# Score products for the row maximum in two 64-row halves, and another order of TensorE's groups

## What was changed

For the maximum only the three leading products are formed (48 rows). The queries are put twice into `q_max`, in rows 0 to 47 and 64 to 111, and the keys into a new buffer `keys_max`, the first 2048 keys in the lower rows and the last 2048 in the upper ones. The two matmuls of a pair then use one half of the array's rows each, and different PSUM banks. In TensorE's order the first pair of a group moves between the two pairs of shifted tiles, and the weighing moves behind the second pair of shifted tiles, with the second maximum pair behind it. The banks of the shifted tiles and their waits stay as they are.

```diff
+KM_RUNS = [(0, 0, 1), (1, 0, 1), (2, 1, 1)]
+QM_RUNS = [(0, 0, 2), (2, 0, 1)]
+ROWS_MAX = HD * 3
+LANE = 64
+HALF_KEYS = TOK // 2
...
+        keys_max = sb("keys_max", [P, 2, HALF_KEYS], BF16)
...
+                for lane in range(2):
+                    for row, first, n in KM_RUNS:
+                        lo = LANE * lane + row * HD
+                        sp.dma_start(keys_max[lo:lo + n * HD, slot, :],
+                                     k_parts[h, first:first + n, :, lane * HALF_KEYS:(lane + 1) * HALF_KEYS]
+                                     ).then_inc(s_keys[slot], 16)
...
-            def score(u, n, slot, key_slot):
...
-                mm = pe.matmul(ps_max[:, max_slot(u, pair, slot), (n % 2) * 512:(n % 2 + 1) * 512],
-                               q_max[0:ROWS, slot, i * P:(i + 1) * P],
-                               keys[0:ROWS, key_slot, c * 512:(c + 1) * 512], start=True, stop=True)
...
+            def score(u, pair, slot, key_slot):
...
+                for lane in range(2):
+                    lo = LANE * lane
+                    mm = pe.matmul(ps_max[:, max_slot(u, pair, slot), lane * 512:(lane + 1) * 512],
+                                   q_max[lo:lo + ROWS_MAX, slot, i * P:(i + 1) * P],
+                                   keys_max[lo:lo + ROWS_MAX, key_slot, c * 512:(c + 1) * 512],
+                                   start=True, stop=True)
+                mm.then_inc(s_scored, 1)
...
                 for g in range(1, GROUPS + 1):
-                    if g < GROUPS:
-                        for q in range(4):
+                    if g == GROUPS:
+                        next_k = 1 - k if tail == 1 else k
+                        pe.wait_ge(s_q_exp[1 - r], Q_EXP_LOADS * (uses + r + 1))
+                    for q in range(4):
+                        if g < GROUPS:
                             shifted(u, 4 * g + q, r, k)
-                            if q == 1:
-                                if g == 1:
-                                    pe.wait_ge(s_vh, h + 1)
-                                weigh(u, g - 1, k)
-                                if 2 * (g - 1) == TURN:
-                                    finish(u - 1, sum_slot(r), PAIRS * (u + 2) + TURN - 1)
-                    else:
-                        begin(u + 1, 1 - r, 1 - k if tail == 1 else k, uses + r, u, k)
+                        else:
+                            shifted(u + 1, q, 1 - r, next_k)
+                        if q == 1:
+                            if g == 1:
+                                pe.wait_ge(s_q_max[r], Q_MAX_LOADS * (uses + 2))
+                                pe.wait_ge(s_keys[score_k], K_LOADS * score_keys)
+                            if 2 * (g - 1) == TURN:
+                                finish(u - 1, sum_slot(r), PAIRS * (u + 2) + TURN - 1)
+                            score(u + 2, 2 * (g - 1), r, score_k)
                     if g == 1:
-                        pe.wait_ge(s_q_max[r], Q_LOADS * (uses + 2))
-                        pe.wait_ge(s_keys[score_k], K_LOADS * score_keys)
-                    for n in range(4):
-                        score(u + 2, 4 * (g - 1) + n, r, score_k)
+                        pe.wait_ge(s_vh, h + 1)
+                    weigh(u, g - 1, k)
+                    score(u + 2, 2 * (g - 1) + 1, r, score_k)
```

More of the change, by code:

```diff
@@ L757, in attend @@
         block = ctx.enter_context(nc.Block())
-        Q_LOADS = 16 * len(Q_RUNS)
-        Q_EXP_LOADS = Q_LOADS + 16 * 4
-        K_LOADS = 16 * len(K_RUNS)
+        Q_MAX_LOADS = 16 * 2 * len(QM_RUNS)
+        Q_EXP_LOADS = 16 * len(Q_RUNS) + 16 * 4
+        K_LOADS = 16 * (len(K_RUNS) + 2 * len(KM_RUNS))
         PAIRS = 16
@@ L786, in load_keys, with load_q_max, load_q_exp @@
                                  k_parts[h, first:first + n, :, :]).then_inc(s_keys[slot], 16)
-            def load_q(buffer, sems, h, j, slot):
+                for lane in range(2):
[4 more added lines that the diff above has]
+                                     ).then_inc(s_keys[slot], 16)
+            def load_q_max(h, j, slot):
+                for lane in range(2):
+                    for row, first, n in QM_RUNS:
+                        lo = LANE * lane + row * HD
+                        sp.dma_start(q_max[lo:lo + n * HD, slot, :],
+                                     q_parts[h + j // NQB, j % NQB, first:first + n, :, :]
+                                     ).then_inc(s_q_max[slot], 16)
+            def load_q_exp(h, j, slot):
                 for row, first, n in Q_RUNS:
-                    sp.dma_start(buffer[row * HD:(row + n) * HD, slot, :],
-                                 q_parts[h + j // NQB, j % NQB, first:first + n, :, :]).then_inc(sems[slot], 16)
+                    sp.dma_start(q_exp[row * HD:(row + n) * HD, slot, :],
+                                 q_parts[h + j // NQB, j % NQB, first:first + n, :, :]).then_inc(s_q_exp[slot], 16)
             def put_shift(u, slot):
@@ L809, in step @@
                     sp.wait_ge(s_scored, PAIRS * (u + 2))
-                    load_q(q_max, s_q_max, h, j + 3, (r + 1) % 2)
+                    load_q_max(h, j + 3, (r + 1) % 2)
                 if not (last and j == NQB - 1):
                     wait(sp, s_shifted, KT * u)
-                    load_q(q_exp, s_q_exp, h, j + 1, (r + 1) % 2)
+                    load_q_exp(h, j + 1, (r + 1) % 2)
                     put_shift(u + 1, (r + 1) % 2)
@@ L817, in _ @@
             for u in range(2):
-                load_q(q_max, s_q_max, 0, u, u)
+                load_q_max(0, u, u)
             sp.wait_ge(s_scored, PAIRS)
-            load_q(q_max, s_q_max, 0, 2, 0)
-            load_q(q_exp, s_q_exp, 0, 0, 0)
+            load_q_max(0, 2, 0)
+            load_q_exp(0, 0, 0)
             put_shift(0, 0)
@@ L863, in _ @@
         def _(pe):
-            def score(u, n, slot, key_slot):
[L866 to L871, removed]
-                    else:
-                        wait(pe, s_reduced, PAIRS * u + pair - (0 if pair == TURN and not first else 1))
-                mm = pe.matmul(ps_max[:, max_slot(u, pair, slot), (n % 2) * 512:(n % 2 + 1) * 512],
-                               q_max[0:ROWS, slot, i * P:(i + 1) * P],
-                               keys[0:ROWS, key_slot, c * 512:(c + 1) * 512], start=True, stop=True)
-                if n % 2:
-                    mm.then_inc(s_scored, 1)
+            def score(u, pair, slot, key_slot):
+                i, c = pair // 4, pair % 4
+                first = isinstance(u, int) and u < 2
+                if pair == TURN + 1 and not first:
+                    pe.wait_ge(s_total, u)
+                else:
+                    wait(pe, s_reduced, PAIRS * u + pair - (0 if pair == TURN and not first else 1))
+                for lane in range(2):
+                    lo = LANE * lane
[4 more added lines that the diff above has]
+                mm.then_inc(s_scored, 1)
             def shifted(u, t, slot, key_slot):
@@ L905, in finish, with begin @@
                 mm.then_inc(s_turned, 1)
-            def begin(u, r, k, uses, before=None, k_before=None):
+            def begin(u, r, k, uses):
                 pe.wait_ge(s_q_exp[r], Q_EXP_LOADS * (uses + 1))
@@ L912, in begin @@
                     shifted(u, q, r, k)
-                    if q == 1 and before is not None:
-                        weigh(before, GROUPS - 1, k_before)
             def step(h, u, r, k, half, uses, tail=None):
@@ L922, in step @@
                 for g in range(1, GROUPS + 1):
-                    if g < GROUPS:
-                        for q in range(4):
-                            shifted(u, 4 * g + q, r, k)
-                            if q == 1:
-                                if g == 1:
-                                    pe.wait_ge(s_vh, h + 1)
-                                weigh(u, g - 1, k)
-                                if 2 * (g - 1) == TURN:
-                                    finish(u - 1, sum_slot(r), PAIRS * (u + 2) + TURN - 1)
-                    else:
-                        begin(u + 1, 1 - r, 1 - k if tail == 1 else k, uses + r, u, k)
+                    if g == GROUPS:
[3 more added lines that the diff above has]
+                        if g < GROUPS:
+                            shifted(u, 4 * g + q, r, k)
+                        else:
+                            shifted(u + 1, q, 1 - r, next_k)
[6 more added lines that the diff above has]
+                            score(u + 2, 2 * (g - 1), r, score_k)
                     if g == 1:
-                        pe.wait_ge(s_q_max[r], Q_LOADS * (uses + 2))
-                        pe.wait_ge(s_keys[score_k], K_LOADS * score_keys)
-                    for n in range(4):
-                        score(u + 2, 4 * (g - 1) + n, r, score_k)
+                        pe.wait_ge(s_vh, h + 1)
+                    weigh(u, g - 1, k)
+                    score(u + 2, 2 * (g - 1) + 1, r, score_k)
             def last_step(u, r, k, uses, more):
```

(10 more changed lines are left out.)

## What the kernel has to compute

```python
q = _apply_rope((x @ w_q.T).reshape(b, s, H, HD), cos, sin)
k = _apply_rope((x @ w_k.T).reshape(b, s, H, HD), cos, sin)
v = (x @ w_v.T).reshape(b, s, H, HD)
att = jnp.einsum('bqhd,bkhd->bhqk', q, k) / jnp.sqrt(HD)
att = jax.nn.softmax(att, axis=-1)
y = jnp.einsum('bhqk,bkhd->bqhd', att, v).reshape(b, s, H * HD)
return y @ w_o.T
```

## Baseline

| what | value |
|---|---|
| median of three runs | 3862.98 us |
| span of the profiled execution | 3856.8 us |
| TensorE (PE) busy | 3718.0 us (96%) |
| VectorE (DVE) busy | 3242.9 us (84%) |
| ScalarE (ACT) busy | 2427.7 us (63%) |
| DVE row maxima, L1046 | 2411.4 us, 2048 of 1219 ns |
| ACT exponentials, L993 | 2222.8 us, 4096 of 595 ns |
| PE shifted scores, L883 | 4096 of 383 ns |
| PE scores for the maximum, L874 | 4096 of 383 ns |
| PE weighing, L893 | 8192 of 607 ns |

### One profiled run, no edit

One profiled execution on the slowest core, in us unless ns is written; L12 is line 12 of the kernel. 1 busy time (PEld: TensorE's weight loads), 2 busy tenths in 40 slices (PEclk: granted clock), 3 DMA queues, 4 the chain that ended last, 5 costly groups with the idle time before them and its releaser, 6 DMA issues. The chain is left out here.

```text
span 3856.8 us, 71133 instructions
## 1 busy us (share of the span) xinstructions
PE 3718.0 (96%) x19878; PEld 1420.5 (37%) x19878; DVE 3242.9 (84%) x4456; ACT 2427.7 (63%) x4597; POOL 464.8 (12%) x508
## 2 busy tenths in 40 slices
PE   4999789999999999999999999999999999997999
PEld 3665423333333333333333333333333333334666
DVE  7996688888888888888888888888888888884787
ACT  1222447777777777777777777777777777775222
POOL 5554600000000000000000000000000000001555
PEclk9999979999999999999999999999999999999999
DMA  2000310000000000000000000000000000000000
GB/s 83 0 0 17 120 21 9 17 8 18 9 17 9 17 10 18 9 17 9 17 9 17 9 19 9 17 9 17 9 17 17 10 18 8 9 7 1 11 15 18
DMA packets 62557, 64.75 MB, mean 17 GB/s; under 512 B 13265, under 2 KB 60113, under 8 KB 60881
## 3 DMA queue, kind: packets, MB, share of 16 engines
q1 hardware_dynamic: 62416, 62.82, 6.3%
HBM read 45.74 MB, written 16.78 MB: 16 GB/s over the span
## 5 line engine op out<-in xcount | busy, mean ns | idle before, releaser
L1046 DVE TENSOR_REDUCE at_maxes<-at_ps_max 128x1 f32<-128x1024 f32 x2048 | 2411.4, 1219 | 389.3 <-PE at_ps_max L874 389.2
L993 ACT ACTIVATE at_probs<-at_ps_exp 128x512 f32<-128x512 f32 x4096 | 2222.8, 595 | 812.4 <-PE at_ps_exp L883 811.5
L883 PE MATMUL at_ps_exp<-at_q_exp,keys 98*128 98x512 bf16 x4096 | 1235.4, 383 | 25.2 <-issue 18.9
L893 PE MATMUL at_ps_sum<-at_probs,vh 128*32 128x512 f32 x8192 | 1095.8, 607 | 1.0 <-ACT at_probs L993 1.0
L874 PE MATMUL at_ps_max<-keys,at_q_max 96*128 96x512 bf16 x4096 | 1071.8, 383 | 24.1 <-DMA at_q_max<-q_parts 19.3
L883 PEld LDWEIGHTS at_ps_exp<-at_q_exp,keys 98*128 98x128 bf16 x4096 | 327.4, 98 | 1034.8 <-ACT at_probs L993 773.0
L874 PEld LDWEIGHTS at_ps_max<-keys,at_q_max 96*128 96x128 bf16 x4096 | 395.7, 97 | 537.3 <-DVE at_maxes L1046 30.7
L841 POOL TENSOR_TENSOR at_shift<-at_neg,at_shift 128x4 bf16<-128x4 f32 x128 | 25.4, 199 | 2962.9 <-DVE at_shift L1038 2962.9
L413 PE MATMUL ffn_ps_gu<-w_gu,ffn_x_turned 128*128 128x352 f32 x1024 | 335.3, 472 | 2.8 <-ACT ffn_x_turned L470 2.8
L893 PEld LDWEIGHTS at_ps_sum<-at_probs,vh 128*32 128x32 f32 x8192 | 161.3, 108 | 434.6 <-ACT at_probs L993 405.7
L480 ACT COPY ffn_h_turned<-ffn_ps_h 128x512 f32<-128x512 f32 x64 | 37.4, 585 | 362.0 <-PE ffn_ps_h L433 362.0
(11 more groups left out here) (104 smaller groups left out, 1558.8 us busy)
## 6 DMA issues: line engine op xcount, KB each, us to landing
keys<-k_parts SPq DMA_DIRECT2D x96, 128.0 KB, 4.4
at_q_exp<-at_shift_t SPq DMA_DIRECT2D x512, 0.5 KB
q_parts<-pj_parts SPq DMA_DIRECT2D x16, 384.0 KB, 2.6
k_parts<-pj_parts SPq DMA_DIRECT2D x16, 384.0 KB, 2.6
at_q_max<-q_parts SPq DMA_DIRECT2D x128, 48.0 KB
at_q_exp<-q_parts SPq DMA_DIRECT2D x128, 48.0 KB
x<-in_x SPq DMA_DIRECT2D x4, 1024.0 KB, 12.8
at_q_max<-q_parts SPq DMA_DIRECT2D x128, 32.0 KB
```

What stands on the lines that cost most here:

```text
L883: pe.matmul(ps_exp[:, EXP_BANK[t % 4], :], keys[0:ROWS + SHIFT, key_slot, t * P:(t + 1) * P], q_exp[0:ROWS + SHIFT, slot, :], start=True, ...
L893: mm = pe.matmul(ps_sum[32 * q:32 * q + VW, :], vh[:, vslot, t, :], probs[:, t % 8, :], start=(g == 0), stop=(g == GROUPS - 1), tile_posit ...
L993: a.activation(probs[:, t % 8, :], ps_exp[:, EXP_BANK[t % 4], :], ACT.Exp, scale=0.25).then_inc(s_exp, 1)
L1046: v.tensor_reduce(maxes[:, slot, n // 4, n % 4:n % 4 + 1], ps_max[:, max_slot(u, n, slot), :], AX.X, ALU.max).then_inc(s_reduced, 1)
```

## Measured

Slower: a run takes 7.5% more time than it did.

The changed kernel takes 4152.55 us (median of four runs, 4151.46 to 4155.90); the kernel before took 3863.09 us beside it. The ratio is 1.0745, with a 95% interval of 1.0729 to 1.0762: 289 us slower.

The account below looks back on a forecast made before the run. TensorE's order was taken to set the pace: 1.20 + 1.92 = 3.12 us a group, 0.29 more than before; over 8 groups of 126 units 290 us, less a little for cheaper maximum pairs: 4130 us, between 3970 and 4250.

Parts of the forecast that it names:

- the first place: TensorE between tiles 4g and 4g+2, sharing a bank: at least 1.20 us, about 0.9 filled, so some 0.3 us waiting per group.
- the plain group: One group in TensorE's order: 3.12 us together, 0.29 more than before; over 8 groups of 126 units 290 us.
- The price of a maximum pair: TensorE's maximum pair: 0.22 us streaming if halves overlap, 0.1 to 0.15 per layout change, 0.35 to 0.45 us in all.
- the second half of the group: TensorE's second shifted pair, weighing and second maximum pair: 0.53 + 0.99 + about 0.4 = 1.92 us.
- The way to the other side: Exponential's loop doesn't bind, a pair costs 0.3 us: group 2.65 us, kernel about 3680 us; chance of faster 0.14.

## Afterwards

### Why the prediction was right, and where two errors cancelled

The kernel became 289 us slower because the new order puts too little work between instructions that wait for one another, at two places: between two shifted tiles that share a PSUM bank, and ahead of VectorE's copy of the weighted sums. With both waits eased in the changed kernel it took 3852.8 us, 300 us less. The forecast was 4130 us and the measurement 4152.55 us; the forecast saw the first place and not the second.

**The main cause, foreseen: two shifted tiles that share a PSUM bank came too close.** The forecast said that the exponential of the first tile must end before the second may start, that this takes 1.20 us, and that one maximum pair no longer fills that time as the weighing did. The trace has 1.15 us, and TensorE has 0.86 us of work in it: 0.29 us of waiting in a plain group (one without the copy and without the transposes of the sums). The 1.20 us held two small errors. It took 0.43 us from a tile's matmul to its exponential, which is the distance at the other pair of the group, where this one has 0.50 us (and 0.49 before the change, 2013.68 to 2014.17). And it added 0.10 us for a weight load, which in the trace starts together with its matmul. With the banks in another order, so that only one of the two tiles waits, the plain group fell from 3.01 to 2.80 us and the kernel from 4152.55 to 3985.63 us. With the new order alone and the old scores the kernel took 4290.25 us and showed nearly the same distance, 1.14 us: the order makes the wait, whatever scores stand in it.

**The price of a maximum pair, foreseen in size but counted in part twice.** The forecast put 0.35 to 0.45 us on a pair with its changes of array layout (among its grounds were two passes of 0.43 us in the weighing, which in the trace start 0.45 us apart, at 2014.21 and 2014.66). The changed kernel's trace has 0.32 us for the pair and, where it stands between shifted tiles, 0.10 more for the shifted pair ahead of it, 0.42 us; the 96-row scores needed 0.43. So a single pair of halves between shifted tiles saves nearly nothing, one behind the weighing 0.12 us (0.32 instead of 0.44), and two pairs together saved 0.23 us of 0.87: with the halves alone in the old order the kernel took 3694.5 us, 171 us less than before the change. The Trainium skill says in "TensorEngine Tiling (Array Packing)", section Tiling Modes (Key Properties), that changing the tiling mode drains TensorE. The trace agrees as far as it can show this: the weight loads of the maximum's scores ran 0.21 us ahead of their matmuls before, under the shifted tiles, and after the change they start only together with their own matmuls, after 0.42 us without a weight load.

**The step that was mis-sized: the plain group.** The forecast took 0.53 + 0.99 + about 0.4 = 1.92 us for the second half of the group and 1.20 for the first, 3.12 together. They were 1.86 and 1.15, 3.01. The mistake in the second half was to put a pair at 0.4 us with its changes of layout beside pieces that already hold such a change: the shifted pair ahead of the weighing takes 0.54 us and the weighing 1.00, as before (0.53 and 0.99), and the pair behind it only 0.32. With 3.01 us the same sum over 8 groups of 126 units would have been about 180 us instead of the 290 that were forecast.

**What the forecast left out, and what made up for this.** VectorE copies the weighted sums out once in a unit, behind a fixed maximum pair. The new order moved the last weighing behind the next pair, so the copy held VectorE up for 1.49 us and then TensorE for 1.09. That group took 3.87 instead of 2.83 us. With the copy one pair later the kernel took 4042.52 us, 110 us less. The forecast looked at the waits between TensorE and ScalarE alone. Its excess of 0.11 us in each group comes to 111 us, and this group, 0.86 us longer than a plain one in each of 126 units, to 108 us; that the two errors cancelled, and the total came out closer than its parts, is luck.

**The way to the other side.** The forecast said that if no tile waited for an exponential, a group would take 2.65 us and the kernel 3680. With that wait eased and the copy moved, the group took 2.80 us and the kernel 3852.8 us, 0.46% below the kernel before. Of the gap of 0.15 us, 0.08 are what is left of the wait (the second shifted pair takes 0.61 instead of 0.53 us); the rest is a few hundredths in each piece, such as 0.32 us for a pair instead of 0.3. The group with the transposes of the sums stays 0.26 us longer than before (3.57 us); what easing it would give back was not tried.

The two halves of the change work against each other: the order alone costs 425 us, the halves alone save 171, and together they cost 289, some 35 more than the sum. In the new order the halves shorten only the pair behind the weighing: from tile 4g to tile 4g+2 it is 1.14 us with the old scores and 1.15 with the halves, so the plain group falls by 0.11 us (3.12 to 3.01), where in the old order it fell by 0.22 (2.83 to 2.61).

### What to carry to other kernels

Before reordering a saturated engine, write down for each buffer how much time the new order leaves between its uses, and set that against the loop through the other engine; work that is taken out of such a gap comes back as a wait. Do the same for every instruction whose place on another engine is fixed by a count, like the copy here. Work that needs a layout of its own was cheaper put together: two pairs of half-array matmuls in a row cost 0.64 us, two single ones 0.74.

### What the runs showed of the hardware

The two halves of a pair ran beside each other: in the records two matmuls of 0.39 us are over within 0.39 us of the first start, and four of them, on two pairs of banks, within 0.61 us. The profile models the ends of matmuls, but the starts say the same: behind four halves the next piece starts after 0.54 us, behind four 96-row matmuls after 0.87. The weight load of a half starts with its matmul in the records and not ahead of it, where the 96-row loads ran 0.21 us ahead. A pair between shifted tiles took 0.42 us, 0.10 of it in the shifted pair ahead, about as long as two 96-row matmuls one after the other (0.43 us); that the late weight loads are the reason is likely, but no run separates it.
